# Plain fp32 products for three-part ones, tiled encoder attention and new instruction orders in an eight-core graph network

## The chip, the cores and the metric

The kernel runs on all 8 cores of one Trainium2 chip. Each core takes an eighth of the graphs, 8 of 64, and works alone; nothing is exchanged. The metric is the device time in microseconds of the slowest core.

Engines are named as the profile names them: PE is TensorE, PEld its weight loads, DVE VectorE, ACT ScalarE, POOL GpSimd, SP the engine that issues DMAs.

## What is computed

Four graph layers run one after the other over x (64 graphs, 128 nodes, 256 features) with the 0/1 adjacency adj. Cut to what matters:

```python
# L0: transformer encoder, 8 heads of 32
nx = ln(x); q, k, v = nx @ wq + bq, nx @ wk + bk, nx @ wv + bv
attn = softmax(q k^T / sqrt(32) + (0.1 * adj * adj where adj > 0, else -inf))
x1 = x + (attn @ v) @ wo + bo
x = x1 + gelu(ln(x1) @ w1 + b1) @ w2 + b2
# L1: two layers of one-head attention (q, k of 128 features, masked), context @ Wc, residual, layer norm
# L2: one-head attention with 256 features, (w @ V) @ Wo, residual, layer norm
# L3: four label masks (adj == 1..4), row means, @ Wd, relu, a GRU-like gate (r, z, n) of six 256x256 products, layer norm
```

## The kernel before

A core's 8 graphs are 4 groups of two graphs (256 tokens). A group passes through the encoder, three attention layers (n = 0, 1, 2, the third with the products Wq Wk^T and Wv Wo fused once at the start) and the label and gate stage. Every engine executes one fixed list of steps, written out as text in `ORDER`; `up1:2` is step `up1` for group 2. An engine works its list strictly in order, each step waits on semaphores, so the lists set which groups overlap.

**Products.** Almost every product is made by `split_product` (line 132) from a high and a low part of both operands in the reduced-precision type fp32r: low x high (L136), high x low (L137), high x high (L138), so three matmuls of one pass each. The parts have to be made: ScalarE or GpSimd writes the high part of an activation or weight, VectorE subtracts and writes the low one (`nxT_split`, `hid_split`, `xT_split`, `y_lo`, `probT_lo`, `Y_lo`, `split_lo` and others). Transposes, the layers' own scores (L1336, L1339) and the weight fusion (L1176) are plain fp32. The masks of the label stage are exact, so the label sums (L1420) take two parts.

**Weights.** 15 chunks of 128 x 1024 land in three slots `raw`; a chunk's load waits until its slot has been split (`lo_done`), and the split chunks live in pairs of tensors, some of them sharing memory with the encoder's.

**Encoder attention.** The heads are 32 features wide. `k_diag` holds, for each of four heads of a chunk, the keys with all other rows zero, so that one 128x512 product gives four heads' scores; `diag_hi` (GpSimd) and `k_lo` (VectorE) build it. The context product gives all cross terms, and `att_diag` (ScalarE) copies the 32x128 diagonal blocks out. `peaks` (VectorE) adds the edge bias, takes row maxima and writes `shift`; `exps` (ScalarE) exponentiates; `probs` (GpSimd) multiplies by the share; `probs_turned` (TensorE) transposes.

**Banks.** PSUM has eight banks. The encoder uses 0 to 3 for q, k, v and scores, 4 and 5 for probabilities and context, 6 and 7 for the MLP. The attention layers work in two sets (banks 0, 1 and 2, 3) that groups 0, 2 and 1, 3 share; labels use 6 and 7, gates 4 and 5, and for the last groups others. `nx_turned` writes bank 0 and so waits for the `shift` of the group before, which tells that its scores have been read.

## Time and profile before

| | us |
|---|---|
| median of 3 runs | 314.71 (314.01 to 315.13) |
| profiled execution, span of its slowest core | 314.0 |
| spans of the 8 cores in it | 309.8 to 314.0 |
| PE busy | 257.1 |
| DVE busy | 250.6 |
| ACT busy | 182.8 |
| POOL busy | 152.7 |

The profiled execution's own time is its span, 314.0 us, 0.7 below the median of the runs. Busy time of TensorE includes the depth of its pipeline, so two matmuls that start 0.12 us apart show 0.28 us each; what a matmul costs in a dense stretch is the distance of starts. A group of instructions that the timeline merges (x8) shows the time from the first start to the last end. The granted clock is the share of 2.4 GHz that TensorE got; it moves between that and 1.2 GHz.

### The profile page before, as it was taken

How to read it: one execution, taken by the hardware profiler on the slowest of the kernel's cores; microseconds unless marked ns; L12 is line 12 of the kernel's file. 1: busy time of each engine (PE TensorE's matmuls, PEld its weight loads, DVE VectorE, ACT ScalarE, POOL GpSimd, SP SyncE). 2: the span in 40 equal slices, each digit the busy share in tenths (PEclk: the TensorE clock that was granted, in tenths of full speed). 3: DMA queues.
4: the chain of work that ended last, by engine and by line, in shares of the span. 5: the costliest groups of instructions: out<-in, count | busy, mean ns of one | idle time of the engine just before them, and what ended most of it. 6: DMA issues, size and time to landing. Idle time of an engine off the chain costs nothing.

```text
span 314.0 us, 5337 instructions; the slowest of 8 cores (309.8 to 314.0 us)
## 1 busy us (share of the span) xinstructions
PE 257.1 (82%) x1808; PEld 238.6 (76%) x1808; DVE 250.6 (80%) x645; ACT 182.8 (58%) x490; POOL 152.7 (49%) x198
## 2 busy tenths in 40 slices
PE   1088767396949889999978989999999999999940
PEld 0086655395849889998978879887999999889930
DVE  4497796987966999889788787999886995877384
ACT  2321935843794547789966757867555547541331
POOL 2287693476064654242813382846825645220345
PEclk9997988986996999999999999999999999999995
DMA  6980007000210002300000111000000000000002
GB/s 153 312 252 6 0 3 201 0 0 3 90 44 2 0 2 90 112 2 1 2 0 3 55 32 66 19 18 1 19 0 2 1 3 0 2 33 2 0 33 67
DMA packets 6762, 12.81 MB, mean 41 GB/s; under 512 B 592, under 2 KB 4688, under 8 KB 6608
## 3 DMA queue, kind: packets, MB, share of 16 engines
q1 hardware_dynamic: 6736, 12.48, 13.3%
q8 instruction: 14, 0.23, 0.3%
q14 instruction: 12, 0.10, 0.1%
HBM read 11.43 MB, written 1.05 MB: 40 GB/s over the span
## 4 chain that ended last, share of the span: by engine, by line
PE 39%; DVE 28%; issue 12%; ACT 10%; POOL 6%; DMA 3%; SPq 1%; DVEq 0%; POOLq 0%
PE bank L136 11%; PE bank L138 10%; PE bank L137 10%; DMA X<-in_x 3%; ACT att_full L651 3%; ACT prob L629 3%; DVE probT_lo L923 3%; DVE k_diag_lo L885 2%; PE bank L1150 2%; PE bank L1420 2%; DVE hidT_hi L832 2%; DVE e_stats L817 1%; POOL rstd L459 1%; POOL maskT L564 1%; DVE X L1028 1%
## 5 line engine op out<-in xcount | busy, mean ns | idle before, releaser
L629 ACT ACTIVATE prob<-prob,shift_e 128x128 f32<-128x128 f32 x64 | 24.8, 389 | 8.6 <-DVE shift_e L908 8.6
L456 POOL TENSOR_SCALAR neg<-mv 128x2 f32<-128x2 f32 x15 | 4.0, 267 | 48.3 <-DVE mv L821 48.2
L651 ACT ACTIVATE att_full<-bank 32x128 f32<-32x128 f32 x64 | 17.2, 268 | 12.4 <-PE bank L138 11.7
L522 POOL TENSOR_TENSOR prob<-prob,share_e 128x1024 f32<-128x1024 f32 x8 | 15.7, 1956 | 13.0 <-DVE share_e L915 13.0
L136 PE MATMUL bank<-n2T_hi,w_lo 128*128 128x256 f32 x64 | 19.2, 300 | 3.0 <-DVE n2T_lo L834 2.9
L661 ACT ACTIVATE hid_full<-bank,cols 128x256 f32<-128x256 f32 x32 | 13.4, 471 | 12.4 <-PE bank L138 10.8
L715 ACT ACTIVATE X<-X,offset,rstd 128x256 f32<-128x256 f32 x30 | 16.2, 594 | 6.7 <-POOL offset L463 6.6
L904 DVE CUSTOM_DVE_ANT_0 prob<-bank,edge_bias 128x128 f32<-128x128 f32 x64 | 14.1, 285 | 6.9 <-PE bank L138 6.9
L136 PE MATMUL bank<-w_hi,hidT_lo 128*128 128x256 f32 x64 | 18.8, 293 | 0.3 <-DVE hidT_lo L834 0.3
L138 PE MATMUL bank<-n2T_hi,w_hi 128*128 128x256 f32 x64 | 18.6, 291 | 0.0
L137 PE MATMUL bank<-n2T_lo,w_hi 128*128 128x256 f32 x64 | 18.6, 291 | 0.0
L137 PE MATMUL bank<-w_lo,hidT_hi 128*128 128x256 f32 x64 | 18.1, 283 | 0.0
L138 PE MATMUL bank<-w_hi,hidT_hi 128*128 128x256 f32 x64 | 18.1, 282 | 0.0
L533 POOL TENSOR_TENSOR X<-X,rows 128x512 f32<-128x512 f32 x11 | 15.1, 1371 | 5.6 <-PE bank L1150 5.3
L136 PE MATMUL bank<-nxT_hi,qkvo_lo 128*128 128x256 f32 x32 | 11.1, 346 | 7.7 <-DVE nxT_lo L834 7.7
L564 POOL TENSOR_SCALAR maskT<-adjT_in 128x256 fp32r<-128x256 int32 x16 | 15.3, 975 | 2.7 <-PE bank L1420 1.5
L535 POOL TENSOR_TENSOR X<-X,rows 128x512 f32<-128x512 f32 x11 | 16.0, 1454 | 0.9
L136 PEld LDWEIGHTS bank<-n2T_hi,w_lo 128*128 128x128 f32 x64 | 12.7, 199 | 3.9 <-issue 3.1
L739 ACT ACTIVATE Y_hi<-bank 128x512 fp32r<-128x512 f32 x16 | 9.4, 593 | 9.2 <-PE bank L138 9.2
L457 POOL TENSOR_SCALAR var_e<-mv_e 128x2 f32<-128x2 f32 x8 | 2.1, 261 | 25.9 <-DVE mv_e L821 25.8
L507 POOL TENSOR_SCALAR k_diag_hi<-kT_hi,quads 128x512 fp32r<-128x512 f32 x16 | 12.7, 809 | 4.0 <-ACT kT_hi L620 4.0
L1225 PE MATMUL bank<-ident,prob 128*128 128x128 f32 x64 | 9.6, 300 | 6.0 <-DVE X L936 3.1
(227 smaller groups left out, 1151.0 us busy)
## 6 DMA issues: line engine op xcount, KB each, us to landing
raw<-in_w SPq DMA_DIRECT2D x15, 512.0 KB, 5.8
rows<-in_rows SPq DMA_DIRECT2D x1, 1408.0 KB, 15.4
out_rows<-X SPq DMA_DIRECT2D x4, 256.0 KB, 2.2
X<-in_x SPq DMA_DIRECT2D x1, 768.0 KB, 10.1
adjT_in<-in_adjT SPq DMA_DIRECT2D x4, 128.0 KB, 2.1
adj_in<-in_adj SPq DMA_DIRECT2D x1, 384.0 KB, 11.6
X<-in_x SPq DMA_DIRECT2D x1, 256.0 KB, 2.8
adj_in<-in_adj SPq DMA_DIRECT2D x1, 128.0 KB, 6.8
```

The costliest lines, as they stand in the source:

```text
L136: pe.matmul(out, s_lo, m_hi, start=start, stop=False, skip_group_check=True)
L137: pe.matmul(out, s_hi, m_lo, start=False, stop=False, skip_group_check=True)
L138: return pe.matmul(out, s_hi, m_hi, start=False, stop=stop, skip_group_check=True)
L522: pool.tensor_tensor(prob[:, b, :, :], prob[:, b, :, :], share.unsqueeze(2).broadcast_to([P, HEADS, P]), ALU.mult).then_inc(ev["prob"], 1)
L533: pool.tensor_tensor(x_, x_, row("norm_g" + name), ALU.mult).then_inc(pool_step, 1)
L535: pool.tensor_tensor(x_, x_, row("norm_b" + name), ALU.add).then_inc(done, 1)
L564: last = pool.tensor_scalar(maskT_of[g.group % 2][:, :, d, :], adjT_in[:, :, :], float(d + 1), None, ALU.is_equal)
L629: last = act.activation(prob[:, b, h, :], prob[:, b, h, :], ACT.Exp, bias=shift[:, h:h + 1], scale=att_scale, accum_out=total[:, h:h + 1])
L651: last = act.activation(att_full[own, c, b * P:(b + 1) * P], bank[4 + c][own, j * P:(j + 1) * P], ACT.Copy)
L661: last = act.activation(hid_full[p % 2][:, j, :], bank[6][:, j * TOK:(j + 1) * TOK], ACT.Gelu, bias=col("b1", 2 * p + j))
L715: last = act.activation(X[:, g.group, b, :], X[:, g.group, b, :], ACT.Identity, bias=offset[:, b:b + 1], scale=rstd[:, b:b + 1])
L904: last = dve.tensor_tensor_reduce(prob[:, b, h, :], bank[2 * b + h // QUADS][:, (h % QUADS) * P:(h % QUADS + 1) * P], edge_bias[:, b, :], ...
```

## The change

It touches nearly every step.

- **Products.** fp32r and all parts are gone. `product` makes one plain fp32 matmul where `split_product` made three. Sums of labels make one where two were made. All steps that split are gone, on ScalarE, GpSimd and VectorE.
- **Weights.** They land in their own places in `w` (15 x 1024 columns) and stay; no slots, no waits of the loads. `weights` waits once for a chunk's landing.
- **Encoder attention.** `scores` (now one step for both graphs) multiplies, for each head, the 32 rows of q and k that are that head's (16 calls of 128x128; four neighbouring heads use four different 32-row strips and four banks, 0 to 3). `attend` multiplies 32 columns of v with a head's transposed probabilities (16 calls, 32x128), each to its own 32 partitions of bank 4. One copy `att` takes all of it.
- **Copies out of PSUM** are shared: `probT` half on ScalarE, half on VectorE, labels likewise, `y` on VectorE.
- **Buffers.** nx, nxT, q, k, v, prob, n2 and the edge bias exist twice; each group has its own attention buffers and its own pair of banks (0, 1 to 6, 7) for layers, labels and gates.
- **Masks** are made on GpSimd (`masked` in `edge_bias`, `graph_mask`).
- **The last group's** final layer norm goes the way of the others (`apply_3`, `affine_3`) instead of `finish_3` on VectorE.
- **Orders.** All five lists are new.

```diff
-def split_product(pe, out, stationary, moving, start, stop):
-    s_hi, s_lo = stationary
-    m_hi, m_lo = moving
-    pe.matmul(out, s_lo, m_hi, start=start, stop=False, skip_group_check=True)
-    pe.matmul(out, s_hi, m_lo, start=False, stop=False, skip_group_check=True)
-    return pe.matmul(out, s_hi, m_hi, start=False, stop=stop, skip_group_check=True)
...
+            def product(out, stationary, moving, start=True, stop=True):
+                for i, (s, m) in enumerate(zip(stationary, moving)):
+                    last = pe.matmul(out, s, m, start=start and i == 0, stop=stop and i == len(stationary) - 1, skip_group_check=True)
+                return last
...
             def load_w(c):
-                slot, used = c.group % SLOTS, c.group - SLOTS + 1
-                if used > 0:
-                    sp.wait_ge(load["lo_done"], used)
-                sp.dma_start(raw[:, slot, :], w_dram[:, c.group * CH:(c.group + 1) * CH]).then_inc(load[f"raw_landed{slot}"], 16)
+                sp.dma_start(w[:, c.group, :], w_dram[:, c.group * CH:(c.group + 1) * CH]).then_inc(w_landed[FIRST_OF[c.group]], 16)
...
+            def scores(g):
+                pe.wait_ge(ev["qk_done"], 2 * g.now)
+                pe.wait_ge(ev["v_done"], g.now)
+                qT, kT = qT_of[g.group % 2], kT_of[g.group % 2]
+                for b in range(PAIR):
+                    for c in range(C):
+                        for j in range(QUADS):
+                            own = slice(HD * j, HD * (j + 1))
+                            last = pe.matmul(score_of(b, c * QUADS + j), qT[own, c, b * P:(b + 1) * P], kT[own, c, b * P:(b + 1) * P],
+                                             start=True, stop=True, skip_group_check=True)
+                last.then_inc(ev["scores"], 1)
...
+            def attend(g):
+                pe.wait_ge(ev["probT_act"], two(g, 1))
+                pe.wait_ge(ev["probT_dve"], two(g, 1))
+                for b in range(PAIR):
+                    for c in range(C):
+                        for j in range(QUADS):
+                            h = c * QUADS + j
+                            last = pe.matmul(bank[4][HD * j:HD * (j + 1), c * TOK + b * P:c * TOK + (b + 1) * P], v_of[g.group % 2][:, b, h * HD:(h + 1) * HD],
+                                             probT[:, b, h, :], start=True, stop=True, skip_group_check=True)
+                last.then_inc(ev["att_psum"], 1)
...
+            def v(g):
+                dve.wait_ge(ev["v_psum"], g.now)
+                wait(dve, ev["att_psum"], g.before - 1)
+                if g.group == 0:
+                    dve.wait_ge(load["rows_landed"], 16)
+                dve.tensor_tensor(v_of[g.group % 2][:, :, :], halves(bank[3][:, :]), row("bv"), ALU.add).then_inc(ev["v_done"], 1)
```

**TensorE at the start.** Before, after the transposes of the first group, each call is three rows (high and low parts of `nxT` against those of `qkvo`):

```order
L1150 MATMUL bank0<-ident,nx 128x128 [waits nx_done,ident_done]
L1150 MATMUL bank0<-ident,nx 128x128 x3
L136 MATMUL bank2<-nxT_hi,qkvo_lo 128x256 [waits nxT_lo]
L137 MATMUL bank2<-nxT_lo,qkvo_hi 128x256
L138 MATMUL bank2<-nxT_hi,qkvo_hi 128x256
```

After, a product of four calls is one row and its repeats; bank 1 is q, bank 2 k, bank 3 v, and the last row is the first score:

```order
L845 MATMUL bank0<-ident,nx0 128x128 [waits nx_done,setup_done]
L845 MATMUL bank0<-ident,nx0 128x128 x3
L850 MATMUL bank1<-nxT0,w 128x256 [waits nxT_done,w0_landed]
L850 MATMUL bank1<-nxT0,w 128x256 x3
L850 MATMUL bank2<-nxT0,w 128x256 [waits nxT_done]
L850 MATMUL bank2<-nxT0,w 128x256 x3
L850 MATMUL bank3<-w,nxT0 128x256 [waits nxT_done,w1_landed]
L850 MATMUL bank3<-w,nxT0 128x256 x3
L898 MATMUL bank0<-kT0,qT0 128x128 [waits v_done,qk_done]
```

The first product now waits for the landing of chunk 0 instead of `nxT_lo`, and the scores wait for `v_done`, which only the second half of a group's scores had to do before.

**TensorE at the third group's transposes.** Before, they stand behind the last scores of group 1 (`scores1:1`), and `wo:0` follows:

```order
L138 MATMUL bank<-k_diag_hi,qT_hi 128x512
L136 MATMUL bank<-k_diag_hi,qT_lo 128x512
L137 MATMUL bank<-k_diag_lo,qT_hi 128x512
L138 MATMUL bank<-k_diag_hi,qT_hi 128x512
L1150 MATMUL bank<-ident,nx 128x128 [waits shift,nx_done]
L1150 MATMUL bank<-ident,nx 128x128 x3
L136 MATMUL bank<-qkvo_hi,attT_lo 128x256 [waits att_lo]
```

After, behind all scores of group 1 (L898) and the second probabilities of group 0 (L911); L922 is `attend:0`, L850 is `q:2`:

```order
L898 MATMUL bank<-kT,qT 128x128 [waits v_done,qk_done]
L898 MATMUL bank<-kT,qT 128x128 x15
L911 MATMUL bank<-ident,prob 128x128 [waits probT_dve,probT_act,prob]
L911 MATMUL bank<-ident,prob 128x128 x7
L845 MATMUL bank<-ident,nx 128x128 [waits shift,nx_done]
L845 MATMUL bank<-ident,nx 128x128 x3
L922 MATMUL bank<-probT,v 32x128 [waits probT_dve,probT_act]
L922 MATMUL bank<-probT,v 32x128 x15
L850 MATMUL bank<-nxT,w 128x256 [waits nxT_done]
```

The transposes of `nx` still wait for `shift` of both graphs of group 1, but half of those peaks no longer lie ahead of the last scores, and `attend:0` now stands behind them instead of ahead.

**SP, from the third transfer of inputs on.** Before, the rows (1408 KB) and the weights, which wait for the splitting:

```order
L399 DMA adj_in<-in_adj 128x6x128
L405 DMA rows<-in_rows 128x2816
L411 DMA raw<-in_w 128x1024 [waits lo_done] x2
L411 DMA raw<-in_w 128x1024
L411 DMA raw<-in_w 128x1024 [waits lo_done] x10
L417 DMA adjT_in<-in_adjT 128x2x128 [waits x1_done]
L417 DMA adjT_in<-in_adjT 128x2x128 [waits maskT_done,x1_done] x3
```

After:

```order
L309 DMA adj_in<-in_adj 128x6x128
L318 DMA rows<-in_rows 128x2816
L321 DMA w<-in_w 128x1024 x8
L312 DMA adjT_in<-in_adjT 128x8x128
L321 DMA w<-in_w 128x1024 x5
L325 DMA out_rows<-X 128x2x256 [waits result_done] x4
```

The rows keep their place; no weight waits any more, and the transposed adjacency comes in one piece among the weights.

## Rows read from the trace of the kernel before

**Rows 1.** The page: busy us of each engine; granted clock in 40 slices.
```profile
PE 257.1 (82%) x1808; PEld 238.6 (76%) x1808; DVE 250.6 (80%) x645; ACT 182.8 (58%) x490; POOL 152.7 (49%) x198
PEclk9997988986996999999999999999999999999995
```

**Rows 2.** Windows: stretch, its length, busy us per engine, clock, DMA, GB/s.
```profile
0.00:15.15 15.15, 1.09 (x5) 0.72 (x5) 6.95 (x16) 4.25 (x5) 2.81 (x12) 1.00 0.83 227
15.15:135.10 119.95, 95.82 (x580) 86.74 (x581) 101.12 (x282) 70.81 (x243) 66.79 (x74) 0.90 0.18 54
135.10:300.20 165.10, 158.55 (x1217) 150.22 (x1216) 133.16 (x332) 104.62 (x238) 77.47 (x104) 1.00 0.04 13
300.20:314.00 13.80, 1.63 (x11) 0.95 (x10) 9.34 (x17) 3.12 (x6) 5.60 (x9) 0.66 0.16 52
```

**Rows 3.** Waits of TensorE: total us, times, longest.
```profile
PE bank L136 <- DVE nxT_lo L834: 7.7, 2, 7.5
PE bank L1150 <- DVE shift_e L908: 3.9, 2, 3.0
```

**Rows 4.** Timeline, TensorE, gate products: start us, length us, instruction.
```profile
282.82 0.28 PE L136 MATMUL bank<-hT_hi,wg_lo 128*128 128x256 f32 x1
284.14 0.28 PE L138 MATMUL bank<-hT_hi,wg_hi 128*128 128x256 f32 x1
```

**Rows 5.** Timeline, TensorE: plain fp32 fusion products, and transposes.
```profile
29.27 1.89 PE L1176 MATMUL bank<-raw 128*128 128x256 f32 x8
35.57 1.09 PE L1225 MATMUL bank<-ident,prob 128*128 128x128 f32 x8 [1.11 <-POOL prob L522]
```

**Rows 6.** Timeline, TensorE: label products with 512 columns.
```profile
265.65 0.39 PE L136 MATMUL bank<-wd_hi,hT_lo 128*128 128x512 f32 x1
265.88 0.40 PE L137 MATMUL bank<-wd_lo,hT_hi 128*128 128x512 f32 x1
```

**Rows 7.** Timeline, TensorE: eight counts with 2 columns, and what follows.
```profile
223.93 1.03 PE L1388 MATMUL bank<-ones,maskT 128*128 128x2 f32 x8
224.83 0.36 PE L136 MATMUL bank<-xT_hi,w_att_lo 128*128 128x256 f32 x1
```

**Rows 8.** One line, L1336, layer scores: ns min/median/max, first and last start.
```profile
L1336 PE MATMUL bank<-q x32: 270/275/275, 135.1 to 229.5; 128*128 128x128 f32 x32
```

**Rows 9.** Timeline of the start, ScalarE and TensorE.
```profile
8.48 1.00 ACT L599 ACTIVATE nxT_full<-bank,cols 128x256 f32<-128x256 f32 x2
14.15 1.06 ACT L594 ACTIVATE qkvo_hi<-raw 128x1024 fp32r<-128x1024 f32 x1 [4.66 <-DMA raw<-in_w]
15.53 0.41 PE L137 MATMUL bank<-nxT_lo,qkvo_hi 128*128 128x256 f32 x1
15.74 0.41 PE L138 MATMUL bank<-nxT_hi,qkvo_hi 128*128 128x256 f32 x1
24.88 0.79 PE L136 MATMUL bank<-k_diag_hi,qT_lo 128*128 128x512 f32 x1 [2.43 <-DVE qT_lo L863]
```

**Rows 10.** Issue of the bias rows (timeline), and the page's time to landing.
```profile
4.66 2.61 SPq L405 DMA_DIRECT2D rows<-in_rows  x1
...
rows<-in_rows SPq DMA_DIRECT2D x1, 1408.0 KB, 15.4
```

**Rows 11.** Timeline: peaks and shift, exponentials, product with the share.
```profile
27.84 0.29 DVE L904 CUSTOM_DVE_ANT_0 prob<-bank,edge_bias 128x128 f32<-128x128 f32 x1 [1.77 <-PE bank L138]
29.65 0.43 DVE L908 TENSOR_SCALAR shift_e<-peak_e 128x8 f32<-128x8 f32 x1
30.11 0.40 ACT L629 ACTIVATE prob<-prob,shift_e 128x128 f32<-128x128 f32 x1 [8.60 <-DVE shift_e L908]
33.21 1.00 ACT L599 ACTIVATE nxT_full<-bank,cols 128x256 f32<-128x256 f32 x2
33.62 1.90 POOL L522 TENSOR_TENSOR prob<-prob,share_e 128x1024 f32<-128x1024 f32 x1 [2.22 <-DVE share_e L915]
```

**Rows 12.** Timeline, TensorE: the last product.
```profile
299.89 0.28 PE L138 MATMUL bank<-oT_hi,wg_hi 128*128 128x256 f32 x1
```

More of the change, by code:

```diff
@@ L9 @@
 CH = 1024
-SLOTS = 3
 HEADS, HD = 8, 32
@@ L828, in norm_apply @@
                 last.then_inc(done, 1)
-            def split(full, parts, done):
-                hi, lo = parts
-                dve.tensor_copy(hi[:, :, :], full[:, :, :]).then_inc(dve_step, 1)
-                dve.wait_ge(dve_step, own.next())
-                dve.tensor_tensor(lo[:, :, :], full[:, :, :], as_f32(hi[:, :, :]), ALU.subtract).then_inc(done, 1)
             def stats1(g):
-                dve.wait_ge(ev["first_x_landed" if g.group == 0 else "x_landed"], 16)
-                norm_stats(norms["_e1"], ev["mv1"], g, e1_stats, g.before)
+                dve.wait_ge(load["first_x_landed" if g.group == 0 else "x_landed"], 16)
@@ L1002, in piece @@
                     if n == 2:
[L1003 removed]
+                        dve.reciprocal(share, total).then_inc(dve_step, 1)
+                        share_step[n, g.group] = own.next()
                         return
@@ L1165, in token_rows @@
                 for b in range(PAIR):
-                    last = product(out[:, b * D:(b + 1) * D], [[t[:, c, b * P:(b + 1) * P] for t in actT] for c in range(C)],
-                                   [[t[:, which, c, :] for t in w] for c in range(C)])
-                return last
-            def fuse(c):
-                pe.wait_ge(load[f"raw_landed{c.group % SLOTS}"], landed(c.group // SLOTS + 1))
-                left, right = (raw[:, c.group % SLOTS, i * C * D:(i + 1) * C * D].rearrange("p (c n) -> p c n", c=C) for i in range(2))
+                    last = product(out[:, b * D:(b + 1) * D], [actT[:, c, b * P:(b + 1) * P] for c in range(C)], [weight[:, c, :] for c in range(C)])
@@ L1174, in fuse @@
+                return last
+            def fuse(i):
+                weights(FUSE)
+                left, right = (w[:, FUSE + i.group, k * C * D:(k + 1) * C * D].rearrange("p (c n) -> p c n", c=C) for k in range(2))
                 for m in range(C):
-                    for k in range(C):
-                        last = pe.matmul(fused_bank[c.group][:, m * D:(m + 1) * D], left[:, k, m * P:(m + 1) * P], right[:, k, :],
-                                         start=k == 0, stop=k == C - 1, skip_group_check=True)
+                    last = product(bank[6 + i.group][:, m * D:(m + 1) * D], [left[:, k, m * P:(m + 1) * P] for k in range(C)], [right[:, k, :] for k in range(C)])
@@ L1263, in piece @@
                         f = (2 * p + j) * P
-                        last = product(bank[6][:, j * TOK:(j + 1) * TOK], [[t[:, c, f:f + P] for t in w1] for c in range(C)],
-                                       [[t[:, c, :] for t in n2T] for c in range(C)])
+                        last = product(bank[6][:, j * TOK:(j + 1) * TOK], [w1[:, c, f:f + P] for c in range(C)], [n2T_of[g.group % 2][:, c, :] for c in range(C)])
                     last.then_inc(ev["up"], 1)
@@ L1426, in out_turned, with gate_part @@
                 pe.wait_ge(lab["mean"], g.four[3])
-                if g.group == 0:
-                    pe.wait_ge(ev["x1_done"], groups)
-                elif g.group < SETS:
-                    pe.wait_ge(lab["pre_done"], g.before)
-                transposes(gate_banks(g)[0], acc).then_inc(lab["oT_psum"], 1)
-            def gate_part(out, w, side, starts, ends):
+                transposes(bank_pair(g)[0], acc_of[g.group % 2]).then_inc(lab["oT_psum"], 1)
+            def gate_part(out, which, side, starts, ends):
@@ L1437, in gate_part @@
                 for m in range(C):
                     for c in range(C):
-                        last = split_product(pe, out[:, m * TOK:(m + 1) * TOK], [t[:, w, c, m * P:(m + 1) * P] for t in wg],
-                                             [t[:, c, :] for t in side], starts and m == 0 and c == 0, ends and c == C - 1)
+                        last = pe.matmul(out[:, m * TOK:(m + 1) * TOK], wg[:, which, c, m * P:(m + 1) * P], side[:, c, :],
+                                         start=starts and m == 0 and c == 0, stop=ends and c == C - 1, skip_group_check=True)
```

829 lines of the change are left out of this document (276 added, 553 removed), and 121 rows, old and new, of the table ORDER.

## The prediction, made before the result was known

> **What bounds the kernel now.** I read the busy shares first, then the windows, then TensorE's waits, then the spacing of single products. TensorE is 82% busy, VectorE 80% [rows 1], but a mean over 314 us hides two regimes. Up to 135.1 us TensorE is busy for 95.8 of 120 us at a granted clock of 0.90, and VectorE for 101.1; from 135.1 to 300.2 us TensorE is busy for 158.6 of 165.1 us at clock 1.00; the last 13.8 us hold no product [rows 2]. So the first 135 us are a latency chain through VectorE's splitting, the next 165 us are TensorE at its rate, and the end is a chain again. The first scores of layer 0 mark the border [rows 8].
>
> Busy time is no measure of TensorE work, since a record's duration holds the pipeline's depth. I take start-to-start spacing. A reduced-precision 128x256 product: 11 steps in 1.32 us, 0.120 us [rows 4]. With 512 columns: 0.23 us (265.65 to 265.88) [rows 6]. A plain fp32 128x256 product is already in this kernel, the weight fusion: 4 products leave 8 records, 1.89 us in all, the last about 0.38 long, so 0.216 us a record and **0.432 us a product** [rows 5]. An fp32 transpose of 128 columns: (1.09 - 0.27)/7, near 0.11 [rows 5]. A 128-column weight load with 2 moving columns: 8 in 0.90 us, 0.112 each, which is the price of the load itself [rows 7].
>
> **TensorE's work.** Before, counted in its order: 408 products of three 256-column parts (408 x 0.360 = 146.9 us), 32 label-sum products of two parts (7.7), 32 label products of three 512-column parts (22.3), 96 block-diagonal parts for encoder scores and attention (96 x 0.232 = 22.3), 216 transposes (23.8), 64 records of layer scores (7.0), 32 counts (3.6), fusion (3.5): **237.1 us**. The other 76.9 us of the span are waits, half clock and pipeline ends.
>
> After, part by part:
> - 408 products at 0.432 instead of 0.360: +29.4. Three parts become one call, but the call costs more than the three: this is the term that decides.
> - Label sums, one fp32 product (0.432) for two parts (0.240): 32 x 0.192 = +6.1. The mask was exact, so this had only two parts.
> - Labels with 512 columns: no plain row; I double the 256-column one, 0.864 against 0.696: +5.4.
> - Counts: two records at the load price: +3.6.
> - Encoder scores and attention: 64 + 64 calls of two records replace 22.3 us. No row shows a 32-row or 32-column tile. Upper end: each record costs what an fp32 128-column pass costs, 0.11, so 256 x 0.11 = 28.2. Lower end: four tiles at a time all the way, 28.2/4, near 7.1. Scores load 128 columns of weights each, attention only 32, and the nearest row for scores is the load price; I take 2.3 us a group for scores, 1.8 for attention, 16.4 in all: -5.9, with ends -15.2 and +6.
>
> Sum 237.1 + 29.4 + 6.1 + 5.4 + 3.6 - 5.9 = **275.7 us** of TensorE work (266 to 288). This alone leaves 38 us for all waits where the kernel before needed 77.
>
> Here a rule is weighed: on one row, products with three passes run at 0.120 a pass and the fp32 ones at 0.216 a record [rows 4, 5]. The Trainium skill (TensorEngine Tiling, Key Properties) says that tiles "can execute LdWeights and Matmul in parallel"; by it the tiled calls cost the lower end, and the work would be 266.4. It speaks for the change, no row here shows it.
>
> **What the other engines lose.** VectorE drops both halves of every split, the diagonal copies and the weight parts: about 125 of its 250 us by its groups, and keeps half of the bank copies. ScalarE loses the 64 small diagonal copies and the weight parts; GpSimd loses the weight parts, k_diag and v, and gains the masks. None of this lies on the path between 135.1 and 300.2 us, where TensorE never waits long. There the cover is TensorE itself, and it grows. In the first 135 us it does lie on the path, so I walk that part.
>
> **The start, walked along the new order** (TensorE's own work is separate from the idle and slow time that I add up):
> - The first transposes and the scaled copy are unchanged (copy 8.48 to about 9.5, but the order no longer puts a weight split ahead, so 8.6 [rows 9]). q starts near 8.6 instead of 15.15: 8.2 us idle. q and k run at 1.2 GHz, half of the full clock, as the first 6 us do now (parts 0.21 apart, 15.53 to 15.74 [rows 9]): +3.5.
> - v needs the second weight chunk (its landing is at 14.15 now, same place in the queue [rows 9]) and is done at 17.3. But scores:0 now waits for v plus its bias row, and the rows land 15.4 us after their issue at 4.66 [rows 10], at 20.1. TensorE waits 17.3 to 20.9: 3.6. The clock falls in such a pause (at 24.88 us now, after 2.4 us idle, a 512-column part lasts 0.79 us, against 0.39 [rows 6, 9]): scores:0 +2.3.
> - Peaks cost 1.81 + 0.43 us a graph, less 0.1 of overlap, 2.15; exponentials 3.1; the product with the share 1.9 [rows 11]. Behind fuse and the second group's transposes: 2.0 idle.
> - **nx_turned:2 stands directly behind scores:1 and probs_turned1:0** and waits for both graphs' peaks of group 1: 4.3 us after scores:1, less 0.9 for the turned probabilities, so 3.4 idle; attend, wo and three products queue behind it. Attend then waits 0.6 for the VectorE copy placed behind those peaks. nx_turned:3 repeats it behind scores:2: 3.4. The same wait costs 3.9 us in two places now [rows 3].
> - attend:1 0.6; up0:0 waits for n2T, which ScalarE has behind the eight exponentials exps1:2: 2.1; two more of 0.2 and 1.3.
> - Sum 8.2 + 3.5 + 3.6 + 2.3 + 2.0 + 4.0 + 3.4 + 0.6 + 2.1 + 1.5 = **31 us** up to the first layer scores, with 74 us of work: they come at 105 us instead of 135.1. The kernel before has 54 there. So the new start really gains 30 us.
>
> After it: the kernel before has 9 us beyond its 156 us of work up to 300.2. Four pairs of banks, one for each group, and a VectorE with half the load should lower that; I take 7, and 2 for clock lost behind the pauses of the start. **Tail:** the last product ends at about 300.2 and the span at 314.0 [rows 2, 12]. Then the chain is the same, except that the last group goes through ScalarE and two GpSimd passes instead of two VectorE passes, which I estimate at +0.5: 14.3.
>
> Total 275.7 + 31 + 7 + 2 + 14.3 = 330.0 span. The 314.0 span belongs to a median of 314.7, so +0.7: **331 us** (about 5% slower).
>
> **Rivals.**
> 1. *Faster: the tiles overlap fully and the order's stalls are covered.* Work 266.4, the start with 19 instead of 31 (no stall at nx_turned, bias rows land with v), 5 later, 14.3: 305 + 0.7, **306 us**. For it: VectorE's load halves and the largest wait of TensorE now ends at a VectorE split [rows 3]. Against it: the two stalls are written in the order and rest on measured peak times. It turns faster once all time outside the work is under 38 us at 275.7, or 47 at 266.4.
> 2. *Only the tiles overlap*: 331 - 9.3 = **322 us**.
> 3. *Tiles bring nothing, or are drained one by one*: +12, **343 us**.
> 4. *The denser TensorE is throttled.* TensorE holds clock 1.00 for 165 us at 96% busy on this core [rows 1, 2], which speaks against it; at the lowest mean clock of a long stretch here, 0.90 [rows 2], the dense 200 us would take 22 us more, **353 us**. The Trainium skill (TensorE: Matmul & The Clock Gate, Part 1) tells of a die-wide limiter at 13/16 once three cores of a die run dense matmuls; by that rule the 200 us would take 246 and the time be 377 us; the 165 us should already show it, and they don't.
> 5. *The change doesn't do what it says*: would the compiler emit one pass for fp32? The fusion rows say two records a call, so I give that next to nothing.
>
> **How the numbers follow.** Forecast 331 (0.50), only tiles overlap 322 (0.16), no gain from tiles 343 (0.14), faster 306 (0.13), level with 314.7, where the waits come out between the two (0.03), throttled 353 (0.04). The range leaves out the fast and the throttled case: 312 to 346. A difference within 0.3% (about 1 us) can't be told from no change. Faster by more: 0.14, within: 0.03, slower: 0.83.
>
> **What would show it.** In the profile after: records of L850 and L959 with 256 columns 0.216 apart; TensorE near 100% in all slices after the first third at clock 1.0; VectorE near 125 us; the first product at 8.6; scores:0 near 21; idle ahead of the nx transposes ended by the shift, about 3.4 us twice; the first layer scores near 105; no product in the last 14 us. I am wrong if fp32 products come closer than 0.2 us, if L898 and L922 differ much from 1.8 to 2.3 us a group, or if TensorE's idle and slow time before the layers is far from 31.

## The result, and the profile after

| | us | ratio to before |
|---|---|---|
| before, median of 4 runs | 314.9 (314.0 to 315.3) | 1 |
| changed kernel, median of 4 runs | 361.25 (360.03 to 362.21) | 1.147, 95% interval 1.142 to 1.151 |
| forecast | 331 (312 to 346) | |

The changed kernel is 46 us slower, where 16 had been forecast. The profiled execution took 362.07 us; its slowest core, 6, has a span of 360.0 us.

The page of that core: busy time of each engine, TensorE's busy tenths and granted clock in 40 slices, and the chain of work that ended last, by engine.

```profile
PE 315.8 (88%) x1560; PEld 255.0 (71%) x1560; DVE 129.8 (36%) x464; ACT 144.5 (40%) x395; POOL 125.5 (35%) x180
...
PE   1848696799979999999999999999999999999930
...
PEclk9969969799988888888888768888888999999985
...
PE 80%; ACT 7%; DMA 5%; DVE 3%; POOL 1%; issue 1%; SPq 1%; POOLq 0%; ACTq 0%; DVEq 0%
```

VectorE is down from 250.6 [rows 1] to 129.8 us, as expected. TensorE is up by 58.7 us of busy time. The row to look at is the clock: before, all slices of the dense part read 9 [rows 1]; now there is a field of eights, between slices that read 9. The windows of the same core show it plainly (stretch, length, busy us of TensorE, its weight loads, VectorE, ScalarE and GpSimd, then the granted clock, DMA share, GB/s):

```profile
0.00:102.90 102.90, 78.53 (x533) 65.64 (x534) 38.15 (x199) 51.72 (x181) 53.79 (x71) 0.90 0.37 112
102.90:119.50 16.60, 13.91 (x88) 11.25 (x87) 4.83 (x12) 8.92 (x17) 3.16 (x2) 0.85 0.00 1
119.50:277.00 157.50, 155.64 (x634) 125.49 (x633) 48.89 (x174) 60.11 (x150) 40.34 (x65) 0.80 0.00 1
277.00:345.20 68.20, 66.58 (x307) 51.96 (x305) 33.87 (x74) 20.29 (x43) 21.22 (x35) 1.00 0.03 8
345.20:360.00 14.80, 1.11 (x4) 0.71 (x4) 4.03 (x7) 3.41 (x7) 6.99 (x8) 0.60 0.11 35
```

From 119.5 to 277 us TensorE is 99% busy at 0.80; from 277 to 345 us it is 98% busy at 1.00. In the kernel before, 165 us at 96% busy ran at 1.00 [rows 2]. The 0.80 is a mean over a short dip to 0.50 and a level of 0.81, some 1.95 GHz, which is neither 1.2 nor 2.4 GHz. Other cores come back earlier. Core 1 in the same execution:

```profile
120.00:190.00 70.00, 69.25 (x311) 57.92 (x311) 14.47 (x52) 29.05 (x65) 12.72 (x21) 0.81 0.00 1
192.00:214.00 22.00, 21.79 (x101) 18.81 (x100) 8.29 (x32) 8.43 (x26) 2.71 (x8) 0.81 0.00 1
221.00:340.00 119.00, 117.78 (x551) 91.71 (x550) 55.57 (x150) 43.29 (x101) 39.15 (x60) 1.00 0.02 5
```

and core 4:

```profile
120.00:190.00 70.00, 69.25 (x311) 57.92 (x310) 14.97 (x52) 29.33 (x65) 12.33 (x20) 0.81 0.00 1
192.00:280.00 88.00, 86.31 (x438) 70.56 (x438) 41.33 (x139) 37.10 (x97) 31.58 (x51) 1.00 0.00 1
```

Read off in such windows, each core has one such stretch, called a spell from here on (short dips to 0.50 inside it, where TensorE had paused): cores 4 and 5 from 32 to 191 us, cores 0 to 3 from 52 or 54 to between 210 and 214, cores 6 and 7 from 116 to 276. The start differs by 84 us; the length is 157 to 162 us each time. Then TensorE runs at 1.00 again, just as busy. 161 us at 0.81 cost 161 x 0.19 = 30 us, which is what the forecast missed.

What one product costs at the two levels, from TensorE's timeline (start, length, instruction): eight records of 128x256 take 2.27 us at 0.81 and 1.89 us at 1.00.

```profile
131.11 2.27 PE L850 MATMUL bank<-w,xT 128*128 128x256 f32 x8
...
285.24 1.89 PE L1092 MATMUL bank<-hT,w 128*128 128x256 f32 x8
```

The 1.89 us are those of [rows 5]: the price of a plain fp32 product, 0.432 us, was right. TensorE's waits (total, times, longest):

```profile
PE bank L845 <- DVE nx L644: 7.1, 1, 7.1
PE bank L898 <- DVE v L661: 5.7, 1, 5.7
PE bank L845 <- DVE shift_e L674: 5.3, 2, 3.1
PE bank L1123 <- DVE new L819: 4.8, 1, 4.8
```

The wait of scores:0 for v and its bias row is there (5.7, forecast 3.6), and so are the two waits of the transposes for the shift (5.3 together, forecast 6.8).

In one of the four runs of the changed kernel, cores 0, 1, 6 and 7 kept a mean clock of 0.934 to 0.959 and took 325.6 to 333.1 us, while cores 2 to 5 had 0.854 to 0.866 and took 355.9 to 360.1. The time of a run is that of its slowest core, so such a run is as long as the others. It says by itself what a spell costs: 27 us from the slowest core without one (333.1) to the slowest with one (360.1).

### The profile page after: what moved, and what is told of

Its sections match the earlier page's. It is cut to its first block, busy times and chain, and to the rows that moved or that the text cites. A ratio compares the mean times of both kernels' runs of the same rounds, so it can differ in the third digit from the quotient of the medians.

```text
span 360.0 us, 4393 instructions; the slowest of 8 cores (351.4 to 360.0 us)
## 1 busy us (share of the span) xinstructions
PE 315.8 (88%) x1560; PEld 255.0 (71%) x1560; DVE 129.8 (36%) x464; ACT 144.5 (40%) x395; POOL 125.5 (35%) x180
## 4 chain that ended last, share of the span: by engine, by line
PE 80%; ACT 7%; DMA 5%; DVE 3%; POOL 1%; issue 1%; SPq 1%; POOLq 0%; ACTq 0%; DVEq 0%
PE bank L850 52%; PE bank L1092 12%; PE bank L959 9%; DMA rows<-in_rows 5%; ACT prob L494 3%; PE bank L845 3%; PE bank L911 1%; PE bank L898 1%; DVE prob L670 1%; PE bank L1123 1%; PE bank L922 1%; PE bank L1028 1%; ACT n2T L467 1%; POOL prob L400 1%; ACT nxT L467 1%
## 5 line engine op out<-in xcount | busy, mean ns | idle before, releaser
L850 PE MATMUL bank<-n2T,w 128*128 128x256 f32 x128 | 36.7, 438 | 4.6 <-ACT hidT L515 2.4
L850 PEld LDWEIGHTS bank<-n2T,w 128*128 128x128 f32 x128 | 27.5, 221 | 9.7 <-ACT hidT L515 2.6
L959 PE MATMUL bank<-w,hidT 128*128 128x256 f32 x128 | 33.4, 415 | 0.0
L850 PE MATMUL bank<-w,hT 128*128 128x512 f32 x64 | 32.7, 648 | 0.4 <-ACT hT L467 0.4
L959 PEld LDWEIGHTS bank<-w,hidT 128*128 128x128 f32 x128 | 26.5, 210 | 4.1
L1092 PE MATMUL bank<-hT,w 128*128 128x256 f32 x96 | 23.8, 394 | 0.0
L1092 PE MATMUL bank<-oT,w 128*128 128x256 f32 x96 | 23.2, 390 | 0.7 <-ACT oT L591 0.7
L515 ACT ACTIVATE hidT<-bank,cols 128x256 f32<-128x256 f32 x32 | 13.4, 471 | 22.3 <-PE bank L850 22.3
L850 PE MATMUL bank<-nxT,w 128*128 128x256 f32 x64 | 19.0, 456 | 3.1 <-ACT nxT L467 3.1
L850 PEld LDWEIGHTS bank<-w,hT 128*128 128x128 f32 x64 | 12.8, 206 | 12.0 <-issue 11.4
L1092 PEld LDWEIGHTS bank<-oT,w 128*128 128x128 f32 x96 | 18.6, 195 | 3.5 <-ACT oT L591 0.9
L1092 PEld LDWEIGHTS bank<-hT,w 128*128 128x128 f32 x96 | 18.5, 198 | 2.4
L850 PEld LDWEIGHTS bank<-nxT,w 128*128 128x128 f32 x64 | 14.5, 232 | 6.6 <-ACT nxT L467 2.5
L850 PE MATMUL bank<-w,xT 128*128 128x256 f32 x64 | 17.8, 429 | 0.0
```

Of the source, the lines that this page charges most:

```text
L515: last = act.activation(hidT[:, 2 * p + j, :], bank[6][:, j * TOK:(j + 1) * TOK], ACT.Gelu, bias=col("b1", 2 * p + j))
L850: last = pe.matmul(out, s, m, start=start and i == 0, stop=stop and i == len(stationary) - 1, skip_group_check=True)
L959: last = pe.matmul(bank[7][:, b * D:(b + 1) * D], hidT[:, 2 * p + j, b * P:(b + 1) * P], w2[:, 2 * p + j, :], start=p == 0 and j == 0 and ...
L1092: last = pe.matmul(out[:, m * TOK:(m + 1) * TOK], wg[:, which, c, m * P:(m + 1) * P], side[:, c, :], start=starts and m == 0 and c == 0, s ...
```

## The experiments

First round: is the clock a matter of the chip, the core, the data, or the products? Four kernels.

**Two cores.** `core_ids=list(range(2))` for eight cores, and the same for **four cores**.

> The changed kernel on cores 0 and 1 alone (the graphs of the other six cores are left out; each core's own work is the same). The profile of the changed kernel shows a granted clock of 0.81 for about 160 us of every core, and the forecast had 1.00 there; 161 us x 0.19 is 30 us, the size of the miss. Theory A: the clock is lowered because many cores run dense plain fp32 products at once. Then two cores alone stay at 1.00 and the span is 360 - 30 = 330 us or less (the bias rows also land sooner). Theory B: it is a matter of the single core and its plain fp32 passes. Then the clock is 0.81 for some 160 us here too and the span is 355 to 360 us.

Measured, one run: 362.2 us, spans 360.0 and 358.8, mean clock 0.856 on both. Core 0 of the two:

```profile
120.00:215.00 95.00, 94.04 (x427) 79.42 (x425) 23.88 (x88) 38.77 (x94) 16.62 (x29) 0.81 0.00 1
222.00:340.00 118.00, 116.78 (x546) 90.78 (x545) 54.79 (x148) 43.28 (x101) 38.99 (x59) 1.00 0.02 5
```

**Zero weights**, eight cores:

```diff
-    shared = {"w": w, ...
+    shared = {"w": np.zeros_like(w), ...
```

> The changed kernel on eight cores, with every weight matrix of zeros: same instructions in the same order, only the numbers that go through TensorE differ, in nearly all products but not in the transposes (so the output is another one). Theory C: the clock follows how much the data make the array switch. Then it stays at 1.00 and the span is about 330 us. Theories A and B, in which only the kind and the density of the passes count: 0.81 for 160 us, 355 to 362 us.

Measured: 334.9 us (334.2, 335.5), clocks 0.939 to 0.955, none of the eight pairs of cores with a spell. The same instructions with other numbers take 26 us less: the first half of theory C holds, that the data decide. That it is their switching is its reading; no run measures it. Its page:

```profile
PEclk9976999779998999999999989999999999999975
```

**Plain products in the kernel before.**

```diff
 def split_product(pe, out, stationary, moving, start, stop):
-    pe.matmul(out, s_lo, m_hi, start=start, stop=False, skip_group_check=True)
-    pe.matmul(out, s_hi, m_lo, start=False, stop=False, skip_group_check=True)
-    return pe.matmul(out, s_hi, m_hi, start=False, stop=stop, skip_group_check=True)
+    return pe.matmul(out, as_f32(s_hi), as_f32(m_hi), start=start, stop=stop, skip_group_check=True)
```

> The kernel before with one edit: each three-part product becomes one plain fp32 product of the high parts (the low parts are still made and waited for, but left out of the sum, so the output is less exact). TensorE's work grows by 408 x 0.072 = 29.4 us, 32 label products x 0.168 = 5.4 us and 32 products of 512 columns in encoder scores and attention, 5.4 us: 40 us. About 30 of it lies in the stretch in which TensorE is the bound. If the clock stays at 1.00: 345 to 355 us. If plain fp32 passes are what brings the clock to 0.81, whatever the order of the work: some 200 us of it at 0.81, 38 us more, 375 to 395 us.

Measured: 340.3 us (339.0, 341.6), ratio 1.080 (1.068 to 1.093). In the dense part (core 0, 120 to 270 us):

```profile
120.00:270.00 150.00, 148.03 (x750) 122.42 (x749) 118.40 (x310) 96.37 (x239) 68.77 (x89) 1.00 0.06 20
```

Three things follow. The time is 5 us below the range on record. The products alone cost 25 us, while their added work is 40; the other 15 disappear in waits that were there before. And TensorE 99% busy with plain fp32 products does not bring the clock down.

Second round: which data, the tiles' or the products'?

**One strip**, so that no two tiles run side by side:

```diff
-                            own = slice(HD * j, HD * (j + 1))
+                            own = slice(0, HD)
...
-                            last = pe.matmul(bank[4][HD * j:HD * (j + 1), c * TOK + b * P:...
+                            last = pe.matmul(bank[4][0:HD, c * TOK + b * P:...
```

> The changed kernel with its encoder scores read from rows 0 to 31 for every head, and its attention written to rows 0 to 31 for every head, so that no two small tiles can run side by side (heads other than the first of each four come out as another computation). Zero weights had left the clock at 1.00, two cores alone had not, so it is a matter of one core and of its data. Theory T: four small tiles at work at once are what brings the clock to 0.81 for some 160 us. Then this kernel stays at 1.00. Theory D: it is the dense plain fp32 products with full mantissas, wherever they are. Then 0.81 for about 160 us stays. By both, the 256 records of scores and attention cost about 0.11 us each instead of 0.03: up to 20 us more of TensorE work, of which some 15 show. T: 360 - 30 + 15 = 345 us. D: 375 us.

Measured: 407.9 us (406.1 to 409.1). 13 of 16 pairs of cores had a spell, seven of them two. Pairs with none took 349.6 to 353.6 us, with one 376.5 to 380.8, with two 395.7 to 407.0. So tiles side by side are not the trigger (theory T, as it stands in this text, falls), and a spell costs 27 us again; the 375 us of theory D fit the pairs with one. The pairs without one give the price of the overlap: about 351 us against about 330 for the changed kernel's undisturbed pairs, 21 us for 256 records. In the trace the busy time of the tiles, which overlaps when tiles do, shows the same (core 2; busy us, mean ns of one). First this kernel:

```profile
L898 PE MATMUL bank<-kT,qT 32*128 32x128 f32 x128 | 21.0, 336 | 5.9 <-DVE v L661 5.9
L922 PE MATMUL bank<-probT,v 128*32 128x128 f32 x128 | 18.2, 313 | 0.1
```

and the changed kernel, core 6:

```profile
L898 PE MATMUL bank<-kT,qT 32*128 32x128 f32 x128 | 5.6, 321 | 5.8 <-DVE v L661 5.7
L922 PE MATMUL bank<-probT,v 128*32 128x128 f32 x128 | 5.2, 311 | 0.1
```

A single record is about as long (321 against 336 ns), and 128 of them take little more than a quarter of the time.

**Zeros for wq, wk, wv, wo alone**, and **zeros for all other weights**:

> The changed kernel with zeros for the four weight matrices of the encoder's attention (wq, wk, wv, wo) alone, so that the small tiles multiply zeros (scores) or by zeros (attention), while up, down, the layers, the labels and the gates run on full data. Theory T (the tiles at work bring the clock down): clock 1.00 for the dense part, about 332 us. Theory D (the dense fp32 products do): 0.81 for 160 us from somewhere after the first up products, 355 to 361 us.

Measured: 335.9 and 355.2 us. In the first run no pair had a spell (spans 330.0 to 333.8); in the second two of four had (350.0 to 353.0).

> The counterpart: wq, wk, wv, wo as they are, zeros for all other weights, so that the small tiles and q, k, v, wo run on full data and nearly all later products on zeros. Theory T: the clock falls to 0.81 at 30 to 120 us as with the full data and stays there for 160 us, 355 to 361 us. Theory D: 1.00, about 332 us.

Measured: 358.3 us (357.5, 359.1); all eight pairs had a spell, from 37 or from 53 us on. What the encoder's attention multiplies matters most, but zeroing it does not exclude a spell, and the zeros of wq to wo reach q, k, v, the tiles and wo alike, so theory T in its strict form is not shown; theory D, which had 1.00 in the second, falls.

Third round.

**One core.** `core_ids=list(range(1))`.

> The changed kernel on core 0 alone (the graphs of the other seven cores are left out). So far cores 0 and 1, 2 and 3, 4 and 5, 6 and 7 fell to 0.81 and came back together, at most 3 us apart, in every run, while different pairs did so at different times, and each spell lasts 158 to 162 us; in one run of the changed kernel two of the pairs stayed at 1.00 and took 326 to 333 us, beside 356 to 360 us on the other two. Theory P: the limit belongs to a pair of neighbouring cores and to what both draw together; one core alone then stays at 1.00 and takes 327 to 333 us. Theory S: each core has its own limit, and the pairs only look alike because they start alike: 0.81 for 160 us, 352 to 360 us.

Measured: 331.6 us (329.6, 331.6, 332.8), no spell in three runs:

```profile
PEclk9999759789997999999999989999999999999975
```

Two neighbours fell, one alone does not: with 14 of 16 pairs fallen on eight cores, three runs without one can hardly be chance. Theory S falls.

**A zero operand in the score tiles**, and **in the attention tiles** (`nought` is a buffer of zeros):

```diff
-  pe.matmul(score_of(b, c * QUADS + j), qT[own, c, b * P:(b + 1) * P], kT[...
+  pe.matmul(score_of(b, c * QUADS + j), nought[own, :], kT[...
```

> The changed kernel with one operand of the encoder's score tiles read from a buffer of zeros, so these tiles multiply by zeros (the softmax then sees only the edge terms); q, k, v, the attention tiles and all later products run on full data. With wq, wk, wv, wo at zero the clock had stayed at 1.00, with all other weights at zero it had not. Theory S1: the score tiles are what brings the clock down: 1.00 in nearly all pairs of cores, 327 to 334 us. Theory S2: they are not (the attention tiles or q, k, v, wo do it): 0.81 for 160 us in most pairs, 352 to 361 us.

Measured: 360.9, 381.6 and 388.7 us: all twelve pairs had a spell, three had two. Full data in the score tiles are not needed.

> The same with the attention tiles: their stationary operand is read from a buffer of zeros instead of v, so that they and, behind them, wo multiply zeros; the score tiles, q, k and v and all later products run on full data. If the attention tiles (or wo) bring the clock down: 1.00, 327 to 334 us. If not: 0.81 in most pairs, 352 to 361 us.

Measured: five runs from 335.9 to 386.1 us. 9 of 20 pairs had a spell, two of them two. The cores of the profiled run, where the pairs 0-1 and 2-3 had one and 4-5 and 6-7 none (core, span, mean clock):

```profile
core 0: 351.5 us, clock 0.875
core 1: 354.0 us, clock 0.873
core 2: 353.8 us, clock 0.875
core 3: 356.0 us, clock 0.869
core 4: 334.3 us, clock 0.935
core 5: 329.0 us, clock 0.951
core 6: 327.4 us, clock 0.955
core 7: 332.5 us, clock 0.939
```

Taking the attention tiles' (and wo's) share away makes a spell rarer, from 14 of 16 pairs to 9 of 20, and no more. Both answers of the text on record were too sharp: it is no single step.

**Tiles in the kernel before**: q, k, v and the probabilities without parts, tiled scores and attention, all other products as they were.

```diff
-                    for c in range(C):
-                        last = split_product(pe, bank[2 * b + c][:, :], [... for t in qT], [... for t in k_diag], True, True)
+                    for b in range(PAIR):
+                        for c in range(C):
+                            for j in range(QUADS):
+                                own = slice(HD * j, HD * (j + 1))
+                                last = pe.matmul(score_of(b, c * QUADS + j), as_f32(qT[0][own, c, b * P:(b + 1) * P]),
+                                                 as_f32(kT[0][own, c, b * P:(b + 1) * P]), start=True, stop=True, ...)
```

(attention and the copies of the probabilities likewise; k_diag, v_split, q_lo, k_lo, the 64 diagonal copies and what prepared them go)

> The kernel before with only the encoder attention of the change: scores in 32-row tiles and attention in 32-column tiles, both plain fp32, no hi/lo parts and no block diagonals for q, k, v and the probabilities; all other products keep their three reduced-precision passes, in before's order. Work of TensorE: 22.3 us of block-diagonal parts go, about 8 us of tiles come, so 14 us less, and VectorE and GpSimd lose their part in it. If tiles alone bring the clock to 0.81 for 160 us (theory T), that costs about 27 us and the time is near 322 us. If it takes the plain fp32 products around them too (theory D), the clock stays at 1.00 and the time is 290 to 303 us, less than both kernels.

Measured: 293.7 us (293.3 to 294.4, 4 runs), ratio to before 0.931 (0.926 to 0.935), no spell in 16 pairs. It beats both kernels, and lies in the range on record for clock 1.00. Its page, and windows of its slowest core:

```profile
PE 237.6 (81%) x1968; PEld 222.8 (76%) x1968; DVE 226.6 (77%) x599; ACT 164.4 (56%) x422; POOL 131.4 (45%) x174
```

```profile
0.00:120.00 120.00, 85.17 (x776) 78.68 (x777) 90.30 (x272) 65.72 (x207) 50.78 (x63) 0.94 0.27 83
120.00:280.00 160.00, 151.00 (x1189) 143.33 (x1188) 128.60 (x314) 96.39 (x211) 75.69 (x103) 1.00 0.05 14
```

Of the gain of 21 us, 15 are TensorE's own work (22.3 us of block-diagonal parts less 7.4 of tiles) and the rest are waits: VectorE has 24 us less to do than before [rows 1], in the part where it was waited for. The first layer scores start at 113.4 us instead of 135.1 [rows 8].

Fourth round: is it the digits?

**Plain products of full mantissas in the kernel before**: as the plain products above, and each copy that makes a high part writes `as_f32(...)`, so the operands of these products are no longer rounded (the label sums keep their two reduced-precision parts).

> The kernel before with plain fp32 products as in the run with the high parts alone (340 us, clock 1.00 throughout the dense part on all cores), but now every copy that makes a high part writes the full fp32 value, so the same instructions in the same order multiply numbers with full mantissas (the low parts come out as zero and are left out of the sum, and the sums over neighbours keep their two reduced-precision passes). Theory M: it is the digits: plain fp32 products of full mantissas draw more than those of rounded numbers, and that is what the pair's limit sees. Then most pairs fall to 0.81 for about 160 us and the time is 362 to 368 us. Theory N: it is the changed kernel's denser start (TensorE busy for 79 of the first 103 us) with its tiles, not the digits. Then 338 to 342 us at clock 1.00.

Measured: 340.5 us (339.4 to 341.6), no spell in 12 pairs. Theory M falls.

**Tiles and full plain products in the kernel before.**

> The kernel before with both halves of the change to TensorE's work: tiled plain fp32 encoder attention and plain fp32 products of full mantissas elsewhere, in before's order with its splitting steps kept as cover. Each half with rounded or reduced-precision operands alone had left the clock at 1.00. If products of full mantissas are enough (theory M), this run and its neighbour without tiles both show 0.81: 293.7 + 25 + 27 = 346 us. If tiles and full plain products must come together, this one falls and the neighbour doesn't. If neither falls, the order of the start is the cause: 315 to 322 us.

Measured: nine runs; five at 317.0 to 318.8, four at 339.2 to 343.0. 5 of 36 pairs had a spell. Four of the five were cores 6 and 7. So in before's order, too, tiles and plain products together bring it about, but seldom; in the changed kernel nearly always (14 of 16). What else the changed kernel does differently must have a part in it. Plain label sums and counts are not that: on core 6 the first of them starts at 202 us, long after every first spell had begun. The order of the start, the weights that land without waiting and the changed work of the other engines remain, and no run takes these apart. The changed kernel's start is the denser one: its TensorE is busy for 78.5 of the first 103 us; this kernel's for 71.1 of the first 100:

```profile
0.00:100.00 100.00, 71.12 (x484) 57.97 (x488) 68.69 (x198) 48.92 (x152) 44.71 (x58) 0.93 0.29 84
```

**Every second core.** `core_ids=[0, 2, 4, 6]`.

> The changed kernel on four cores, 0, 2, 4 and 6, one of each pair (the graphs of the other four are left out). Cores 0 to 3 together had fallen to 0.81, core 0 alone had not. Theory P (the limit belongs to a pair of neighbours and to their sum): 1.00 on all four, 327 to 333 us. If what counts is how many cores of the chip run, four should fall as four did: 352 to 360 us.

Measured: 356.8 and 356.1 us. In the first run the first two of the four had a spell (354.7, 352.5) and the last two none (327.9, 329.9); in the second all four had. They fell two by two, like neighbours; whether the launch really placed them apart can't be told from the profile, so this run does not settle the geometry.

**One core, transposes later.**

```diff
-        "probs_turned1:0 nx_turned:2 attend:0 q:2 wo:0 v:2 k:2 probs_turned0:1 scores:2 probs_turned1:1 nx_turned:3 "
-        "n2_turned:0 attend:1 up0:0 wo:1 v:3 q:3 ...
+        "probs_turned1:0 attend:0 wo:0 nx_turned:2 q:2 v:2 k:2 probs_turned0:1 scores:2 probs_turned1:1 n2_turned:0 "
+        "attend:1 up0:0 wo:1 nx_turned:3 v:3 q:3 ...
```

> The changed kernel on core 0 alone, where the clock is not lowered, with the transposes nx_turned:2 behind attend:0 and wo:0, and nx_turned:3 behind attend:1, up0:0 and wo:1 on TensorE (ScalarE's copies moved behind them in the same way); before it is the same on one core at 331.6 us. The prediction put 3.4 us of idle time on each of the two, and the trace of the changed kernel shows 2.2 and 3.1. If these waits cost the span what they last, and attend and wo fill them: 331.6 - 4 = 327 us or a little less. If attend and wo only wait in their place (for the turned probabilities that ScalarE and VectorE copy), or if the time is taken up again by the chain of group 0 that follows: 330 to 333 us.

Measured: 335.4 us (334.6 to 335.9), 3.8 us slower than the 331.6. Its waits:

```profile
PE bank L845 <- DVE n L644: 3.7, 1, 3.7
PE bank L922 <- DVE probT L688: 3.2, 2, 2.8
...
PE bank L850 <- ACT attT L508: 1.1, 2, 0.7
...
PE bank L845 <- DVE shift_e L674: 0.9, 1, 0.9
```

The waits for the shift shrink from 6.1 (below) to 0.9, and in their place attend waits 3.2 for VectorE's copy and n2_turned 3.7 for its rows. Both stand behind the same peaks on VectorE. So the first outcome of the text on record, a gain, is out; the second had 330 to 333 us, and even it was too kind. Whether the new place is really worse is less sure: as ratios to the kernel before, the two have 1.042 to 1.057 and 1.054 to 1.066.

## Why the prediction was wrong, by its own steps

**The step that failed** is rival 4 and its 0.04: TensorE holding clock 1.00 for 165 us at 96% busy "speaks against it". That row was about reduced-precision products in before's order, and I let it stand for another mix of work. Without the spell the time comes out at the forecast: on one core the changed kernel takes 331.6 us, forecast 331; undisturbed pairs of eight cores span 325.6 to 333.1, forecast 330.0; eight cores with zero weights take 334.9. Rival 4's price, 22 us, was low against the 27 to 30 measured, because it took the level 0.90 of another stretch.

The Trainium skill (TensorE: Matmul & The Clock Gate, Part 1) describes a limiter at 13/16 that is driven by current and spared by zero operands. With both the runs agree: the level is 0.81, and zero weights keep 1.00. They do not agree with its statement that it takes three busy cores of a die, since two cores had the spell, nor that it lasts as long as the load: by that the dense 200 us would have made 377 us, and 161 us of it made 361.

That a sum came out right does not make its terms right. On one core, against the forecast (TensorE's timeline of that run):

```profile
53.59 1.17 PE L898 MATMUL bank<-kT,qT 32*128 32x128 f32 x32
...
90.67 1.08 PE L922 MATMUL bank<-probT,v 128*32 128x128 f32 x32
...
99.95 0.61 PE L850 MATMUL bank<-q 128*128 128x128 f32 x4
...
310.50 3.62 PE L1092 MATMUL bank<-oT,w 128*128 128x256 f32 x16
```

- *Tiles*: forecast 2.3 and 1.8 us a group. The 32 records of a group start within some 0.9 us, so all tiles cost about 7.4 us, not 16.4: -9. That is the lower end of the range, and rival 2 had it (0.16); the nearest row, a lone weight load, was the wrong one to lean on. Here the trace agrees with the Trainium skill (TensorEngine Tiling, Key Properties), whose parallel loads and products the prediction had weighed.
- *Start*: first layer scores at 99.95 us, forecast 105. Counted by the records ahead of them, 64.1 us of that is work with tiles at their real price, so idle and slow time is 35.8 instead of 31: +4.8. (At the prediction's own prices the count gives 72 us of work, not its 74.) The single waits are in the next fence.
- *Between* the first layer scores and the last product (314.1): 214.2 us. Work 266.7 - 64.1 = 202.6, so 11.6 of waits and lost clock, forecast 7 + 2: +2.6.
- *Tail*: 329.8 - 314.1 = 15.7, forecast 14.3: +1.4. Outside the span: 1.8, forecast 0.7.

The sum of the misses in the span is 0.2 us, by luck. The four work terms for products, labels, sums and counts held: their records start 0.216 us apart with 256 columns, 0.43 with 512 and 0.112 for a count.

```profile
PE bank L845 <- DVE nx L644: 6.6, 1, 6.6
PE bank L845 <- DVE shift_e L674: 6.1, 3, 3.1
PE bank L1123 <- DVE new L819: 4.8, 1, 4.8
PE bank L850 <- ACT nxT L467: 3.4, 3, 1.2
PE bank L911 <- POOL prob L400: 2.6, 2, 2.2
PE bank L850 <- ACT hidT L515: 2.4, 1, 2.4
PE bank L850 <- ACT n2T L467: 2.2, 1, 2.2
PE bank L898 <- DVE v L661: 0.9, 1, 0.9
```

The bias rows hardly delay v on one core (0.9 us), but by 5.7 with eight cores loading at once; yet eight-core pairs without a spell are no slower, so it seems that a later wait covers this one. The two largest waits at nx_turned (1.84 and 3.14 of the 6.1) were real, but they were not a fault of the order: what TensorE does in their place waits for the same VectorE.

**Where the 46 us come from**, in measured differences:

| step | us | difference |
|---|---|---|
| before | 314.9 | |
| tiles alone, in before's order | 293.7 | -21.2 |
| and plain products (median of the five runs without a spell) | 317.3 | +23.6 |
| and all the rest: sums, counts, orders, buffers, copies (zero weights, so no spell) | 334.9 | +17.6 |
| and the spell, with the real weights | 361.25 | +26.4 |

All of these are times of the slowest of eight cores; the 331.6 us of one core alone lie 3 us under the 334.9. Of the 17.6, the plain label sums and counts are 9.7 by the forecast's terms; that is argued from them, not measured apart. What is left says something of the new orders. Take the span less TensorE's work at the prices of the sum: 314.0 - 237.1 = 77 us before; 292.5 - 222.2 = 70 with tiles; 317.0 - 257.0 = 60 with plain products too; 329.8 - 266.7 = 63 in the changed kernel on one core, and 65 to 67 on the slowest of eight with zero weights (spans 332.1 and 333.5). Resident weights, a VectorE with half the load, four pairs of banks and five new orders brought no saving over before's order with the same products. This was a second misreading. The forecast held the new start to be worth 30 us as such. Idle and slow time ahead of the first layer scores, by the same count of records: 55 us before, 43 in the old order with tiles and plain products (they start at 119.4 us, behind 76.7 of work), 36 in the changed kernel on one core. Of the 19 us that are saved there, 12 come in the old order too, where longer products fill the waits that the splitting leaves, and the rest is lost again later.

**Open** remains what exactly starts a spell. In these runs it took a second core at work, data other than zeros, and both tiles and plain products; something in the changed kernel's start makes it likely; the data of no single step of attention are indispensable. Staggering two neighbours, and tests of the order with everything else fixed, were not tried.

One thing the traces show of every start. Core by core they hold 46 starts, 44 first ones and 2 second ones. Each came out of 1.00, 3 to 24 us after the clock had come back from 0.50, and all first spells began between 31 and 116 us, where TensorE still pauses. Core 6 of the changed kernel:

```profile
105.95:109.20 3.25, 3.25 (x8) 2.62 (x9) 0.86 (x1) 0.00 (x0) 0.84 (x1) 0.50 0.00 0
109.40:115.40 6.00, 6.00 (x33) 5.24 (x31) 1.02 (x3) 3.60 (x8) 0.00 (x0) 1.00 0.01 3
115.60:204.80 89.20, 88.24 (x406) 74.91 (x406) 23.84 (x88) 36.19 (x87) 16.64 (x29) 0.81 0.00 1
```

The second spells of the one-strip trace began 7 us after such a return, at 246 us. None began deep in a long stretch at 1.00, and such stretches last up to 249 us in the changed kernel (on a core without a spell) and up to 259 with full plain products in before's order. So a load that goes on for long was not enough in any trace; that the return from a pause has a part in a start is a guess that no run tests.

## What to carry to other kernels

A change is a bundle: here one part was worth -21 us and the others, with the spell, cost 67 together, and only taking it apart showed it. Cost a product by the spacing of its records, not by the number of calls: one plain fp32 call (0.432 us) is dearer than three reduced-precision ones (0.360). When a change makes TensorE denser or its operands wider, give a lowered clock a real chance even if the kernel before shows none, and look at every core's clock: run the kernel on one core to see its time without it.

## What the runs showed of the hardware that was not expected

- The level 0.81 comes in spells of 156 to 163 us in the traces, whatever the kernel does meanwhile: begun near 32, 38, 54, 65, 76 or 116 us, ended about 160 us later, often under 98 to 99% busy TensorE; only a second one, begun at 246 us, was shorter, 147 us, as the last product came first. Between cores of one execution a spell costs 19 to 28 us, and a core can have two.
- Neighbouring cores (0-1, 2-3, 4-5, 6-7) enter it within 0.3 us of each other and leave it within some 5 us, while other pairs of the same chip can differ or have none; one core alone had none in three runs of the changed kernel and three with its transposes later, where the one run on two cores had it on both.
- The pairs with a spell, by kernel: kernel before 0 of 96, changed kernel 14 of 16 (on two cores 1 of 1, on four 2 of 2), zero weights 0 of 8, zeros in wq to wo 2 of 8, zeros elsewhere 8 of 8, zero score operand 12 of 12, zero attention operand 9 of 20, one strip 13 of 16; in before's order: tiles 0 of 16, plain products 0 of 8, with full mantissas 0 of 12, tiles and full plain products 5 of 36.
- 32-row and 32-column fp32 tiles on four strips overlap: 0.029 and 0.026 us a record at full clock, against 0.114 for the 32-row ones on one strip.
